# A decoder layer's query stack: sent by the batch, or by group of four heads behind each unit's maxima rows

### What is the reference?

```python
def _L0_attn_ref(x_bld, Wq, Wkv_down, Wk_up, Wv_up, Wout):   # 16 heads of 64, latent of 32
    q_blhd = jnp.einsum('bld,dhk->blhk', x_bld, Wq)
    latent_bll = jnp.einsum('bld,dc->blc', x_bld, Wkv_down)
    k_blhd = jnp.einsum('blc,chk->blhk', latent_bll, Wk_up)
    v_blhd = jnp.einsum('blc,chk->blhk', latent_bll, Wv_up)
    attn = jnp.einsum('bqhd,bkhd->bhqk', q_blhd, k_blhd) / jnp.sqrt(jnp.asarray(HD, dtype=x_bld.dtype))
    ...
    attn = jax.nn.softmax(jnp.where(mask, attn, neg_inf), axis=-1)
    y_blhd = jnp.einsum('bhqk,bkhd->bqhd', attn, v_blhd)
    return jnp.einsum('bqhd,hdo->bqo', y_blhd, Wout)
x = x + _L0_attn_ref(_layernorm(x, axis=-1), ...)
x = x + _L0_xattn_ref(_layernorm(x, axis=-1), ...)
x = x + _L0_ffn_ref(_layernorm(x, axis=-1), ...)
```

### Which lines change?

Each group of the stack is sent by twelve DMAs of its own (three parts of four heads, 32 rows each) with a semaphore of its own for each of the two buffers. Of batch 0, groups 0 to 2 are sent ahead of unit 0's maxima rows, and group 3 behind unit 1's. Then SP sends, behind the maxima rows of unit u + 1, group u % 4 of the batch after unit u's. Before, batch 0 went in two steps (group 0, then groups 1 to 3 with twelve DMAs together), and a later batch in one step of twelve DMAs behind the maxima rows of the second unit of the batch ahead. A unit's scores now wait for their own group, and ACT's copy to group g of `qhi` for group g of the batch ahead.

```diff
--- before.py
+++ after.py
@@ -138,7 +138,7 @@
 
         for names in (
 
-                "x0_in x_in wA_in wkv_in wB_in cross_w_in router_w_in ffn_w_in qstack_first qstack0 qstack1 max_rows0 max_rows1 slot_x_in0 slot_x_in1 slot_x_in2 slot_x_in3",
+                "x0_in x_in wA_in wkv_in wB_in cross_w_in router_w_in ffn_w_in qstack_g0b0 qstack_g1b0 qstack_g2b0 qstack_g3b0 qstack_g0b1 qstack_g1b1 qstack_g2b1 qstack_g3b1 max_rows0 max_rows1 slot_x_in0 slot_x_in1 slot_x_in2 slot_x_in3",
 
                 "values_out0 values_out1 values_out2 values_out3 values_back slot_y_out0 slot_y_out1 slot_y_out2 slot_y_out3 y_out",
 
@@ -311,23 +311,16 @@
             for dst, src in ((w_vT, wvT), (w_out, wout)):
                 sp.dma_start(dst[:, :, :], src).then_inc(s["wB_in"], 16)
 
-            def stack(b):
-
-                if b >= 2:
+            def stack(b, g):
+
+                if b >= 2 and g == 0:
                     sp.wait_ge(s["scoresT_ready"], ITEMS * G * (b - 1))
-                groups = [(0, 1, "qstack_first"), (1, G, "qstack0")] if b == 0 else [(0, G, f"qstack{b % 2}")]
-                for lo, hi, done in groups:
-                    stack_groups(b, lo, hi, done)
-
-            def stack_groups(b, lo, hi, done):
-                q = qstack[b % 2]
-                for row, part, ready, count in ((0, qhi, "qhi_ready", G * b + hi), (LD, qhi, "qhi_ready", G * b + hi),
-                                                (2 * LD, qlo, "misc_free", MISC[("q", (b, hi - 1))] + 1)):
+                for row, part, ready, count in ((0, qhi, "qhi_ready", G * b + g + 1), (LD, qhi, "qhi_ready", G * b + g + 1),
+                                                (2 * LD, qlo, "misc_free", MISC[("q", (b, g))] + 1)):
                     sp.wait_ge(s[ready], count)
                     for i in range(HG):
-                        dst = q[row:row + LD, :, :].rearrange("p (g i) t -> p g i t", i=HG)[:, lo:hi, i, :]
-                        sp.dma_start(dst.bitcast(F32), part[i * LD:(i + 1) * LD, lo:hi, :].bitcast(F32)
-                                     ).then_inc(s[done], 16)
+                        sp.dma_start(qstack[b % 2][row:row + LD, g * HG + i, :].bitcast(F32),
+                                     part[i * LD:(i + 1) * LD, g, :].bitcast(F32)).then_inc(s[f"qstack_g{g}b{b % 2}"], 16)
 
             def mrows(u):
 
@@ -337,13 +330,16 @@
                     sp.dma_start(qstack[b % 2][R3 + r:R3 + r + 1, g * HG:(g + 1) * HG, :].bitcast(F32),
                                  max_rows[r * HG:(r + 1) * HG, u % 2, :].bitcast(F32)).then_inc(s[f"max_rows{u % 2}"], 16)
 
-            stack(0)
+            for g in range(G - 1):
+                stack(0, g)
             mrows(0)
             for u in range(NU - 1):
                 b, g = divmod(u, G)
                 mrows(u + 1)
-                if g == 0 and b + 1 < B:
-                    stack(b + 1)
+                if u == 0:
+                    stack(0, G - 1)
+                if b + 1 < B:
+                    stack(b + 1, g)
                 if u == NU - G:
 
                     sp.wait_ge(s["scoresT_ready"], ITEMS * (NU - G))
@@ -578,10 +574,8 @@
                 if kind == "q":
                     b, g = a
                     act.wait_ge(s["misc_full"], i + 1)
-                    if b == 1 and g == 0:
-                        act.wait_ge(s["qstack_first"], 16 * 3 * HG)
-                    if b >= 1 and g == 0:
-                        act.wait_ge(s[f"qstack{(b - 1) % 2}"], 16 * 3 * HG * ((b - 1) // 2 + 1))
+                    if b >= 1:
+                        act.wait_ge(s[f"qstack_g{g}b{(b - 1) % 2}"], 16 * 3 * HG * ((b - 1) // 2 + 1))
                     nc.scalar.activation(qhi[:, g, :], pb, ACT.Copy).then_inc(s["qhi_ready"], 1)
                 elif kind == "latT":
                     act.wait_ge(s["misc_full"], i + 1)
@@ -1179,11 +1173,8 @@
                 b, g = divmod(u, G)
                 j, heads = SCORE_TILES[k]
                 nn = NS * u + k
-                if u == 0 and k == 0:
-                    pe.wait_ge(s["qstack_first"], 16 * 3 * HG)
-                    pe.wait_ge(s["misc_free"], MISC[("latT", b)] + 1)
-                if k == 0 and u == 1 or k == 0 and g == 0 and b >= 1:
-                    pe.wait_ge(s[f"qstack{b % 2}"], 16 * 3 * HG * (b // 2 + 1))
+                if k == 0:
+                    pe.wait_ge(s[f"qstack_g{g}b{b % 2}"], 16 * 3 * HG * (b // 2 + 1))
                     pe.wait_ge(s["misc_free"], MISC[("latT", b)] + 1)
                 if nn == NS + LEAD:
                     pe.wait_ge(s["max_ready"], nn)
```

### What does the profiler show before the change?

The page is one execution under the profiler, slowest core; times in us unless marked ns, Lnnn a source line. Parts: engine busy times, 40 slices in busy tenths (PEclk is TensorE's granted clock), DMA queues, the critical chain, the costliest instruction groups (busy, mean ns, idle before and its releaser), DMA issues.

```text
span 542.0 us, 10800 instructions
## 1 busy us (share of the span) xinstructions
PE 476.2 (88%) x3758; PEld 361.0 (67%) x3758; DVE 347.1 (64%) x802; ACT 221.7 (41%) x420; POOL 263.6 (49%) x369
## 2 busy tenths in 40 slices
PE   5769995998989988999999986897686899999994
PEld 5346563665756666666766654776575899999864
DVE  6455473775667757477773537786955776677764
ACT  1504352553445524455562214545234344444350
POOL 8300561665457636477573614673275740172064
PEclk9955796999999999799996897898877999999998
DMA  8480083000920029001101480000011232243122
GB/s 312 147 174 1 2 164 72 2 2 3 182 53 3 3 48 189 2 4 31 55 3 39 132 347 22 1 1 1 0 41 58 90 108 69 70 123 95 40 82 75
DMA packets 34273, 38.57 MB, mean 71 GB/s; under 512 B 4428, under 2 KB 25708, under 8 KB 33708
## 3 DMA queue, kind: packets, MB, share of 16 engines
q1 hardware_dynamic: 31884, 30.66, 22.4%
q0 software_dynamic: 2336, 7.21, 3.8%
HBM read 14.57 MB, written 10.44 MB: 46 GB/s over the span
## 4 chain that ended last, share of the span: by engine, by line
PE 65%; DVE 12%; DMA 6%; SPq 5%; POOL 5%; issue 4%; ACT 2%; DVEq 0%; POOLq 0%
PE ps L1218 9%; PE ps L1197 8%; PE ps L1233 7%; PE ps L1406 7%; PE ps L1395 7%; SPq L329 4%; PE ps L1199 3%; DMA big<-mT 3%; PE ps L1164 3%; PE ps L1174 3%; PE ps L1151 3%; POOL probT L538 2%; PE ps L1169 2%; PE ps L1126 2%; PE ps L1344 2%
## 5 line engine op out<-in xcount | busy, mean ns | idle before, releaser
L771 DVE TENSOR_REDUCE negm<-ps 128x1 f32<-128x384 f32 (+3 forms) x176 | 106.3, 638 | 66.9 <-PE ps L1199 66.0
L625 ACT ACTIVATE probT<-ps 128x1024 f32<-128x1024 f32 (+3 forms) x128 | 87.9, 699 | 96.0 <-PE ps L1218 96.0
L491 POOL TENSOR_SCALAR_AFFINE_SELECT probT<-probT 128x256 f32<-128x256 f32 x128 | 53.5, 419 | 141.9 <-ACT probT L625 141.8
L1197 PE MATMUL ps<-lstack,big 96*128 96x128 f32 (+3 forms) x256 | 85.0, 407 | 6.4 <-DMA big<-qlo 6.4
L1218 PE MATMUL ps<-big,lstack 98*128 98x512 f32 (+3 forms) x256 | 79.0, 402 | 11.4 <-DMA big<-mT 10.6
L1218 PEld LDWEIGHTS ps<-big,lstack 98*128 98x128 f32 x256 | 44.3, 204 | 40.8 <-issue 24.3
L1197 PEld LDWEIGHTS ps<-lstack,big 96*128 96x128 f32 x256 | 56.4, 223 | 8.8 <-DMA big<-qlo 4.0
L538 POOL DMA_INDIRECT probT<-y_slots,posi x32 | 30.7, 960 | 64.9 <-DMA y_slots<-ystage 55.7
L1199 PE MATMUL ps<-mask_qk,identb 128*128 128x128 bf16 x256 | 61.9, 248 | 0.0
L477 POOL TENSOR_TENSOR early<-probT 128x768 f32<-128x768 f32 x32 | 58.2, 1819 | 0.0
L1395 PE MATMUL ps<-xslotT,f_upE 128*128 128x128 f32 x368 | 49.1, 277 | 2.4 <-DVE f_upE L1039 2.0
(11 more groups left out here) (163 smaller groups left out, 801.2 us busy)
## 6 DMA issues: line engine op xcount, KB each, us to landing
big<-qhi SPq DMA_DIRECT2D x24, 256.0 KB, 5.2
big<-qlo SPq DMA_DIRECT2D x12, 256.0 KB, 7.1
x_slots<-probT POOLq DMA_DIRECT2D x2, 1472.0 KB, 9.4
xg<-x_slots SPq DMA_DIRECT2D x46, 64.0 KB
y_slots<-ystage SPq DMA_DIRECT2D x46, 64.0 KB, 1.5
f_up<-in_wup SPq DMA_DIRECT2D x1, 2304.0 KB, 8.9
f_dn<-in_wdown SPq DMA_DIRECT2D x1, 2304.0 KB, 14.4
big<-qhi SPq DMA_DIRECT2D x8, 192.0 KB, 4.1
```

Of the source, the lines that this page charges most:

```text
L491: nc.gpsimd.affine_select(out=probT[:, n % PIECES, :, 0:P], in_=probT[:, n % PIECES, :, 0:P], compare_op=ALU.is_ge, fill=0.0, base=0, patt ...
L625: nc.scalar.activation(probT[:, n % PIECES, :, 0:w], ps[:, 2 + 2 * (n % 2):4 + 2 * (n % 2), 0:w], ACT.Exp).then_inc(s["probs_ready"], 1)
L771: nc.vector.tensor_reduce(neg_max[:, u % 2, j, heads[0]:heads[0] + nh], ps[:, score_bank(nn), 0:nh * w].rearrange("p (h n) -> p h n", h=nh ...
L1197: nc.tensor.matmul(ps[:, score_bank(nn), m * w:(m + 1) * w], qstack[b % 2][0:R3, h, j * P:(j + 1) * P], lstack[0:R3, b * L:b * L + w], sta ...
```

### How fast was the old version?

| what | value |
| --- | --- |
| median of 3 runs (lowest to highest) | 535.38 us (535.38 to 538.37) |
| span of the profiled execution | 542.0 us |
| PE busy, DVE, POOL, ACT | 476.2 us (88%), 347.1, 263.6, 221.7 |
| share of PE in the chain that ended last | 65%; DMA 6%, SP's queue 5% |
| attention's transposed scores (L1218) | first at 47.6 us, last at 311.6 |
| first plain scores (L1197) | at 27.5 us |
| idle of PE ahead of the second unit's plain scores | 3.80 us, until 39.68 |
| first issue of maxima rows (L337) | at 43.73 us |
| PE's last work before the wait ahead of unit 2 | ends at 81.77 us |
| unit 2: first transposed scores to the transposes of the next maxima (L1156) | 88.03 to 98.75 us |
| unit 5: the same | 154.16 to 161.64 us |
| unit 9: the same | 217.15 to 227.66 us |
| L1156 of units 2 and 3 | at 98.75 and 111.18 us |
| DMAs by SP into the stack, high and low part (L329) | 40 and 20 |

### What did the forecast say?

It took the kernel to be bound, where the change acts, by transfers PE waits for. Unit 2's earlier start (3.6 us, start and new wait included), its clock (3.2) and later waits (4.3) sum to 11.1, less half: 524.8 us, range 519.5 to 531.

### Did it help?

Faster: a run takes 3.5% less time than it did.

The changed kernel takes 518.78 us (median of 4 runs, 517.24 to 519.60) against 536.32 us of the kernel before on the same chip: ratio 0.9653, 95% interval 0.9615 to 0.9690.

The account below looks back on a forecast made before the run.

Parts of the forecast that it names:

- The rows ahead of the third unit of a batch would no longer be late: PE's waits for maxima rows, 6.26, 2.15 and 2.18 us, shrink or go: unit 2 starts 3.6 us earlier, the others give 4.3.
- Half clock was priced only behind the 6.3 us wait, at 3.2 us: In unit 2, without the long stall no half clock follows: 10.7 us to its transposes becomes 7.5, a gain of 3.2 us.
- the slow stretch behind unit 10: After 217.15 us, a slow stretch of 3.0 us might go or come elsewhere; half a microsecond less than the sum was counted.
- The start would give 2 us: Before unit 1, scores gain about 3.4 us, but the first maxima rows stand behind group 2's issues, so 2 us is kept.
- A new wait of ACT for group 3 of batch 0 would cost about 4.6 us: In unit 0, group 3 goes behind unit 1's rows, so ACT's copy of batch 1's group 3 comes at 71, 4.6 us late.
- 132 more issues on SP would not hold up the rows: On SP, 132 more issues at 0.64 us each; called the strongest way to slower, with slower by over 1% at 0.04.
- the way to 545 us: On SP, if small pieces cost 1.1 us to issue, 14.4 us exceeds a unit's 12.43; rows some 2 us late, about 545.
- Behind attention nothing changes: In the part of the kernel after attention, no change in time was expected.
- The forecast's sum: Over the whole kernel, the expected gains added to 11.1 us, of which half a microsecond less was counted.

### Why was the prediction wrong in its size?

The main cause of the 17.5 us: the query stacks of batches 1 to 3 no longer go whole, in twelve pieces of 256 KB, between the maxima rows of two units (a unit is one batch and one group of four heads; its first transposed scores wait for its two rows of maxima). With that part of the change alone the kernel took 516.6 us against 538.1, 21.5 us less. It removes three waits of PE, ahead of units 2, 6 and 10, of 6.3, 2.1 and 2.2 us (10.6 together), and the half clock (1.2 instead of 2.4 GHz) that followed most of them. In three profiles with these waits, two of the kernel before and one of a kernel that sends only batch 0 by group, the three unit-to-unit intervals around them were together 17.3, 21.9 and 19.2 us longer than three undisturbed ones of 12.43 us. That is 19.5 us on average, so 8.9 us of it is clock.

The points of the prediction, one by one:

- *The rows ahead of the third unit of a batch would no longer be late* (it called them units 2, 5 and 9; they are 2, 6 and 10). Right: all three waits are gone.
- *Half clock was priced only behind the 6.3 us wait, at 3.2 us*, and the slow stretch behind unit 10 (3.0 us) was left open, "may go or come elsewhere". This is the step that failed: the half clock behind the two short waits was put at nothing. It measured 5.3 us on average, beside 3.6 behind the long wait, so the clock's part was 8.9 us and not 3.2. Of the eight short waits (2.1 to 2.4 us) in the four profiles that had them (these three, and that of the test told below), seven had a fallen clock behind them. The exception is the one ahead of unit 6 in the first profile, and it was this unit that the prediction took as its measure of undisturbed work. The cause was tested: with no large transfers, but rows sent so late that PE stood 2.43 us ahead of units 6 and 10, the clock fell to half behind both, and the kernel took about 10.7 us longer, twice the 4.9 us of waits. The Trainium skill, page "TensorE: Matmul & The Clock Gate", section "HAM oscillation — how this bites in real kernels", describes the same chain, a wait for a DMA and matmuls at the lower clock behind it. The traces here agree on the chain; the DMA waits of the page's kernel are about 3 to 5 us, and here waits of 2.07 to 2.43 us had it too.
- *The start would give 2 us.* Too low: the first transposed scores came at 43.9 instead of 47.6 us. This part alone, batch 0 by group with no new wait, measured 4.0 us, or 3.0 us beside the other part (516.6 to 513.6). The maxima rows behind group 2's twelve issues were issued at 41.2, not 42, and landed in 1.85 us.
- *A new wait of ACT for group 3 of batch 0 would cost about 4.6 us.* Right, and 5.2 us in size: with this group sent ahead of unit 1's rows and nothing else changed, the kernel took 513.6 us, and its trace was 5.2 us shorter between the copies of unit 1's and unit 2's maxima rows. In the changed kernel's trace PE stood 3.37 us early in unit 1, for ACT's exponentials, which had queued behind the waiting copy, and the clock dipped behind that as well.
- *132 more issues on SP would not hold up the rows.* Right: a piece of 64 KB took 0.63 us to issue, so a group took 7.5 us of a unit's 12.43; the way to 545 us was closed by this. The 1.1 us of the large pieces did not carry over to small ones; what sets it stays open, as it was seen with the DMA engines full and once, at 24.79 us, with their share at 0.46.
- *Behind attention nothing changes.* From the last maxima copy to the end it took 252.2 to 259.9 us over all profiles, in no order with the change (254.97 changed, 252.28 and 259.93 before). The spread goes with the clock: the mean granted clock of that part was 0.94 in the two shortest and 0.90 and 0.91 in the two longest. It makes a difference of two single profiles (24.6 us of span) wrong by several us; the timed medians are what counts.

The forecast's sum with its terms as measured: 10.6 us of waits (10.6 forecast), 8.9 of clock (3.2), 3.0 of start (2), less 5.2 for the new wait (4.6) is 17.3 us, against 17.5 measured. The agreement is partly luck. The clock's part is a mean of three profiles that lie up to 4.7 us apart, and with the later batches alone by group the timed gain was 21.5 us, where waits and clock make 19.5. My own first sum after the result was wrong too: I gave the start 3.5 us for an earlier rise of the clock. The kernel before rose early as well in a second profile (whole by 52 us), and so did the kernel with the old start and only the later batches by group.

### What carries over to other kernels?

When a small transfer that PE will wait for shares a queue with bulk, look at its landing time and not only at its issue: cut the bulk so that what is issued ahead of the small one has landed by then, and put the small one first; the two were done together here. Price a wait of PE with the granted clock of the microseconds behind it, from more than one profile, since the fall does not follow each time. And when sends are spread out, check who overwrites their source: one group placed two steps too late gave back about 5 us of the 24.5 that were there.

### What did the runs show of the hardware that I had not expected?

- Waits of PE of only 2.1 to 2.4 us, in otherwise dense work, had a half clock behind them in 7 of 8 cases; each then cost 4 to 6.9 us in all where the clock fell, the wait included.
- With the first transposed scores at 43.9 to 48.1 us, the clock rose from half to whole between about 47 and 61 us. The same kernel did it near 61 in one execution and near 52 in another, and the time from unit 0's copy to `mT` to unit 1's differed by 3.8 us (18.41 against 14.56) for no change of code.
- Twelve copies of 256 KB within SBUF ran at 201 GB/s, with the DMA share at 1.08. By that a whole stack of 3.1 MB takes about 16 us (an estimate), more than one unit of 12.43; issued from 69.2 us on, it was still moving when the next unit's rows went out at 82.3.
